# A second ring of whole tiles in a mixture-of-experts stage, and one register read for four steps

**Trace summary.** The page is one execution under the profiler, slowest core; times in us unless marked ns, Lnnn a source line. Parts: engine busy times, 40 slices in busy tenths (PEclk is TensorE's granted clock), DMA queues, the critical chain, the costliest instruction groups (busy, mean ns, idle before and its releaser), DMA issues.

```text
span 444.3 us, 12192 instructions
## 1 busy us (share of the span) xinstructions
PE 358.0 (81%) x3638; PEld 264.4 (60%) x3639; DVE 281.9 (63%) x824; ACT 239.0 (54%) x910; POOL 211.7 (48%) x242
## 2 busy tenths in 40 slices
PE   5789999999999999999888765989888898982000
PEld 3656866687777777777665432976555566650000
DVE  3335453477788787778877777776565565651596
ACT  2263764586786868778682222545454554540035
POOL 7222232132755737476574364677555565655000
PEclk9799999999999999999896965999999999997555
DMA  6411526026354363625461126465444555533994
GB/s 181 120 49 22 166 54 162 25 60 162 110 154 154 108 173 118 184 71 143 155 207 56 61 84 179 156 190 135 124 130 144 150 149 155 159 124 107 399 374 142
DMA packets 58800, 62.17 MB, mean 140 GB/s; under 512 B 16312, under 2 KB 51471, under 8 KB 58763
## 3 DMA queue, kind: packets, MB, share of 16 engines
q1 hardware_dynamic: 51851, 44.37, 35.6%
q0 software_dynamic: 6912, 17.35, 10.9%
HBM read 33.83 MB, written 25.26 MB: 133 GB/s over the span
## 4 chain that ended last, share of the span: by engine, by line
PE 38%; issue 17%; DVE 13%; POOL 12%; SPq 12%; DMA 4%; ACT 2%; POOLq 1%; ACTq 0%; DVEq 0%
SPq L466 9%; POOL pb L553 6%; POOL rows L564 6%; PE bank_m L1051 4%; PE bank_t L728 3%; PE bank_s L718 3%; PE bank_m L685 3%; PE bank_o L745 2%; PE bank_m L1030 2%; PE bank_m L694 2%; PE bank_s L989 2%; PE bank_t L1030 2%; DMA keys_sb<-parts 2%; SPq L311 1%; PE bank_m L677 1%
## 5 line engine op out<-in xcount | busy, mean ns | idle before, releaser
L553 POOL TENSOR_TENSOR pb<-pb,rs 128x512 f32<-128x512 f32 (+1 forms) x64 | 59.7, 933 | 112.9 <-DVE rs L1348 112.7
L1105 ACT ACTIVATE pb<-bank_s,mx 128x128 f32<-128x128 f32 (+1 forms) x256 | 87.0, 354 | 16.6 <-DVE mx L1341 15.9
L564 POOL DMA_INDIRECT rows<-xs,slot x56 | 55.5, 991 | 24.7 <-issue 13.9
L1114 ACT ACTIVATE pt<-bank_t 128x512 f32<-128x512 f32 (+1 forms) x64 | 38.4, 600 | 40.8 <-PE bank_t L728 40.6
L1105 ACT ACTIVATION_READ_ACCUMULATOR pb<-bank_s,mx 128x1 f32 x256 | 52.8, 206 | 0.0
L728 PE MATMUL bank_t<-ident,pb 128*128 128x128 f32 (+1 forms) x256 | 41.3, 285 | 6.3 <-POOL pb L553 4.5
L602 POOL DMA_INDIRECT parts<-qx,xs x34 | 33.4, 983 | 23.4 <-DVE qx L1723 15.0
L1341 DVE TENSOR_REDUCE mx<-bank_s 128x4 f32<-128x512 f32 (+1 forms) x64 | 38.7, 607 | 7.5 <-PE bank_s L718 7.5
L718 PE MATMUL bank_s<-kt,qx 64*128 64x128 f32 (+1 forms) x512 | 37.3, 283 | 1.5 <-DMA qx<-qt 1.4
L718 PEld LDWEIGHTS bank_s<-kt,qx 64*128 64x128 f32 x512 | 36.5, 200 | 2.6 <-DMA qx<-qt 1.9
L728 PEld LDWEIGHTS bank_t<-ident,pb 128*128 128x128 f32 (+1 forms) x256 | 27.9, 136 | 14.0 <-issue 5.9
(11 more groups left out here) (254 smaller groups left out, 877.8 us busy)
## 6 DMA issues: line engine op xcount, KB each, us to landing
rows<-pad_rows SPq DMA_DIRECT2D x8, 516.0 KB, 6.9
xs<-rows SPq DMA_DIRECT2D x64, 64.5 KB
keys_sb<-in_L_ffn_keys SPq DMA_DIRECT2D x16, 256.0 KB, 3.2
values_sb<-in_L_ffn_values SPq DMA_DIRECT2D x8, 512.0 KB, 5.8
keys_sb<-parts SPq DMA_DIRECT2D x8, 512.0 KB, 7.2
values_sb<-parts SPq DMA_DIRECT2D x8, 512.0 KB, 13.2
xg<-rows SPq DMA_DIRECT2D x32, 64.5 KB
wqkv_sb<-rows SPq DMA_DIRECT2D x32, 64.5 KB
```

The costliest lines, as they stand in the source:

```text
L553: pool.tensor_tensor(out=p3, in0=p3, in1=rs[u][:].unsqueeze(2).broadcast_to([P, GP, kw]), op=ALU.mult)\
L564: pool.indirect_dma_start(rows_dram, bass.IndirectOffsetOnAxis(ap=slot_of(b)[:, n:n + 1], axis=0), xs_of(b)[:, t, k, :], None).then_inc(la ...
L1105: ins = act.activation(pb[u][:, f], bank_s[u][:, f], ACT.Exp, bias=mx[u][:, a:a + 1], accum_out=rsum[u][:, a:a + 1])
L1114: act.activation(pt[g % 2][0:kw, :], bank_t[0:kw, :], ACT.Copy).then_inc(pt_done, 1)
```

**Old kernel.**

- time, median of 3 runs: 445.63 us (444.27 to 446.12)
- profiled execution's own time: 446.11 us
- span of the profiled execution: 444.3 us, mean granted TensorE clock 0.915
- PE (TensorE matmul) busy: 358.0 us, 81%
- DVE (VectorE) busy: 281.9 us, 63%
- ACT (ScalarE) busy: 239.0 us, 54%
- POOL (GpSimd) busy: 211.7 us, 48%
- scatters of results, L602, GpSimd: mean 983 ns
- chain that ended last: PE 38%, issue 17%, DVE 13%, POOL 12%, SyncE's queue 12%
- the stretch 300 to 340 us: PE busy 35.57, DVE 23.05, ACT 20.70, POOL 24.59 of 40 us

**Reference program.**

```python
xt = x.reshape(-1, D)                                   # 2048 x 256
gates = sigmoid(einsum('nd,ed->ne', xt, expert_sel))    # 32 experts
sel_val, sel_idx = top_k(gates, 4)
gate_full = zeros_like(gates).at[arange(N)[:, None], sel_idx].set(sel_val)
scores = relu(einsum('nd,edf->nef', xt, keys)) * gate_full[:, :, None]
out = einsum('nef,efv->nv', scores, values)
x = layernorm(x + out)
```

**Change tried.** The first 16 steps, not 8, have whole tiles: a first ring of 16 tiles as before, and a second of 16 from the final counts. There remain 24 steps of halves, 96 halves. A third table is made: VectorE computes the second ring's where that of the halves was (18 linked operations, not 15), and that of the halves between the two rings. TensorE reads ten values of a packed list of experts once for four steps of halves, in place of four values twice in each step; ScalarE reads two values, not four.

```diff
-    NHALF = P
-    NP2 = FULL // 2 + NHALF // 4
+    NHALF = 96
+    NFULL = FULL
+    NP2 = NFULL + NHALF // 4
+    SECOND_STEPS = 18
...
-        tabs = [sb("full_tab", [1, 2, FULL], I32), sb("half_tab", [1, 2, NHALF], I32)]
+        tabs = [sb("full_tab", [1, 2, FULL], I32), sb("second_tab", [1, 2, FULL], I32)]
+        half_rows = sb("half_rows", [1, NHALF], I32)
+        half_exps = sb("half_exps", [1, 2, NHALF // 2], I32)
...
             w(sp, tables, 2)
             w(sp, scattered_last, 16 * TB * TOPK)
-            halves_of_ring(1)
-            with sp.Fori(2, NP2 // XRING) as m:
+            for k in range(0, XRING, 2):
+                r = table(sp, 0, XRING + k, NE * SEG - P)
+                rows_of(1, k, r[0:2])
+                rows_of(1, k + 1, r[2:4])
+            w(sp, tables, 3)
+            halves_of_ring(2)
+            with sp.Fori(3, NP2 // XRING) as m:
                 halves_of_ring(m)
...
+            def first_experts(m, steps):
+                return entries(pe, half_exps[:, 0], ((m - 2) * XRING + steps[0]) * 2, 2 * len(steps), NE - 1)
+
             turn_rows(0, 0)
-            pe.wait_ge(table_step, FULL_STEPS + TABLE_STEPS)
+            pe.wait_ge(table_step, FULL_STEPS + SECOND_STEPS)
+            turn_table(FULL)
+            for s in range(1, XRING + 2):
+                tiles(s, 0, XRING)
+            pe.wait_ge(table_step, FULL_STEPS + SECOND_STEPS + TABLE_STEPS)
             turn_table(NHALF)
-            for k in range(1, XRING + 2):
-                tiles(k)
-            w(pe, tables, 2)
-            for k in range(XRING):
-                half_tiles(1, k)
-            with pe.Fori(2, NP2 // XRING) as m:
-                for k in range(XRING):
-                    half_tiles(m, k)
+            for s in range(XRING, NFULL + 2):
+                tiles(s, XRING, NFULL)
+            w(pe, tables, 3)
+            es = first_experts(2, range(0, 3))
+            for k in range(4):
+                half_tiles(2, k, 0, es)
+            es = first_experts(2, range(2, 7))
+            for k in range(4, XRING):
+                half_tiles(2, k, 2, es)
+            with pe.Fori(3, NP2 // XRING) as m:
+                for half in range(0, XRING, 4):
+                    es = first_experts(m, range(half - 2, half + 3))
+                    for k in range(half, half + 4):
+                        half_tiles(m, k, half - 2, es)
...
             turned_rows(0, 0)
-            keep_table(1, NHALF)
+            keep_table(1, FULL)
             for k in range(1, XRING):
                 tiles(0, k, 0, XRING)
             for k in range(2):
                 tiles(1, k, 0, XRING)
+            half_table()
+            keep_halves()
             for k in range(XRING):
-                tiles(1, k, XRING, NP2)
+                tiles(1, k, XRING, NFULL)
+            for k in range(2):
+                tiles(2, k, XRING, NFULL)
+            for k in range(XRING):
+                tiles(2, k, NFULL, NP2)
```

More of the change, by code:

```diff
@@ L45, in decoder_layer @@
     HR = P // 2
-    NHALF = P
-    assert NHALF * HR >= (B * S * TOPK - FULL * P) + NE * (HR - 1)
-    NP2 = FULL // 2 + NHALF // 4
+    NHALF = 96
+    assert NHALF * HR >= (B * S * TOPK - 2 * FULL * P) + NE * (HR - 1)
+    assert B * S * TOPK - NE * (P - 1) > 2 * FULL * P
+    NFULL = FULL
+    NP2 = NFULL + NHALF // 4
     RING = 4
@@ L306, in table, with entries @@
         def table(eng, of, i, most):
-            first = isinstance(i, int) and i < XRING
-            tab = tabs[0 if first else 1][:, of]
-            at = i * 2 if first else (i - XRING) * 4
+            return entries(eng, tabs[i // XRING][:, of], i % XRING * 2, 4, most)
+        def entries(eng, tab, at, n, most):
             return nc.values_load_multi_w_load_instructions(
-                tab[0:1, bass.ds(at, 4)], engines=(eng.engine,), min_val=0, max_val=most,
+                tab[0:1, bass.ds(at, n)], engines=(eng.engine,), min_val=0, max_val=most,
                 skip_runtime_bounds_check_because="the table's entries are in range for any counts")[1]
@@ L461, in halves_of_ring @@
                 for k in range(XRING):
-                    r = table(sp, 0, m * XRING + k, NE * SEG - HR)
+                    r = entries(sp, half_rows, (m * XRING + k - NFULL) * 4, 4, NE * SEG - HR)
                     w(sp, y_sent[k], m * 32)
@@ L601, in send @@
                 for j in range(2):
+                    if isinstance(m, int) and m * XRING + k == NFULL and j == 1:
+                        for n in range(XRING):
+                            w(pool, y_sent[n], 32 * 2 + 16 * (n == k))
                     pool.indirect_dma_start(parts_dram, bass.IndirectOffsetOnAxis(ap=xg[k][:, j, D:D + 1].bitcast(U32), axis=0),
@@ L608, in _ @@
             for k in range(XRING):
-                if k == 4:
-                    for n in range(4, XRING):
-                        w(pool, y_sent[n], 32)
                 send(1, k)
-            with pool.Fori(2, NP2 // XRING) as m:
+            for k in range(XRING):
+                send(2, k)
+            with pool.Fori(3, NP2 // XRING) as m:
                 for k in range(XRING):
@@ L984, in turn_rows @@
                 i, u = m * XRING + k, k % 2
-                pe.wait_ge(xg_in[k], m * 64 + 32)
+                pe.wait_ge(xg_in[k], m * 64 if not isinstance(m, int) or m > 0 else 32)
                 w(pe, gx_copied, i - 1)
@@ L1014, in _, with half_hidden @@
             bank_ht = [bank_o, bank_s[2]]
-            def half_hidden(m, k):
-                i, u, n = m * XRING + k, k % 2, (m - 1) * XRING + k
-                es = table(pe, 1, i, NE - 1)
+            def half_hidden(m, k, es):
+                i, u, n = m * XRING + k, k % 2, (m - 2) * XRING + k
                 pe.wait_ge(gx_copied, i + 1)
@@ L1027, in half_hidden @@
                         for h in range(2):
-                            keys = keys_sb[:, bass.ds(es[2 * j], 1), c, :].rearrange("p a f -> p (a f)") if h == 0 else \
+                            keys = keys_sb[:, bass.ds(es[j], 1), c, :].rearrange("p a f -> p (a f)") if h == 0 else \
                                 expert_keys[u][:].rearrange("p j (c f) -> p j c f", c=DC)[:, j, c, :]
@@ L1035, in turn_hidden @@
             def turn_hidden(m, k):
-                u, n = k % 2, (m - 1) * XRING + k
+                u, n = k % 2, (m - 2) * XRING + k
                 pe.wait_ge(hr_ready, n + 1)
@@ L1048, in half_products @@
                     for h in range(2):
-                        values = values_sb[:, bass.ds(es[2 * j], 1), :].rearrange("p a v -> p (a v)") if h == 0 else \
+                        values = values_sb[:, bass.ds(es[j], 1), :].rearrange("p a v -> p (a v)") if h == 0 else \
                             expert_values[k % RING][:, j, :]
@@ L1053, in half_products, with tiles, half_tiles @@
                 last.then_inc(y_done, 1)
[L1055 to L1063, removed]
+            def tiles(s, start=0, stop=NFULL):
+                if start <= s < stop:
+                    turn_rows(s // XRING, s % XRING)
+                if start <= s - 1 < stop:
+                    hidden((s - 1) // XRING, (s - 1) % XRING)
+                if start <= s - 2 < stop:
+                    products((s - 2) // XRING, (s - 2) % XRING)
+            def half_tiles(m, k, first, es):
                 before = (m if k >= 1 else m - 1, (k - 1) % XRING)
@@ L1068, in half_tiles, with of @@
                 known = isinstance(s, int)
+                def of(step):
+                    return es[2 * (step - first):2 * (step - first) + 2]
                 if not known or s < NP2:
                     turn_rows(m, k)
[L1071 to L1075, removed]
+                if not known or NFULL <= s - 1 < NP2:
+                    half_hidden(*before, of(k - 1))
@@ L1076, in half_tiles @@
+                if not known or s - 2 >= NFULL:
+                    half_products(*third, of(k - 2))
+                if not known or NFULL <= s - 1 < NP2:
                     turn_hidden(*before)
+            def first_experts(m, steps):
+                return entries(pe, half_exps[:, 0], ((m - 2) * XRING + steps[0]) * 2, 2 * len(steps), NE - 1)
             turn_rows(0, 0)
-            pe.wait_ge(table_step, FULL_STEPS + TABLE_STEPS)
-            turn_table(NHALF)
-            for k in range(1, XRING + 2):
-                tiles(k)
@@ L1089, in _ @@
+            es = first_experts(NP2 // XRING, range(-2, 0))
             for k in range(2):
-                half_tiles(NP2 // XRING, k)
+                half_tiles(NP2 // XRING, k, -2, es)
         @block.scalar
@@ L1248, in _ @@
             weights_of_ring(RING)
+            w(act, tables, 2)
+            weights_of_ring(2 * RING)
+            weights_of_ring(3 * RING)
+            w(act, tables, 3)
             bank_ht = [bank_o, bank_s[2]]
             def keep_hidden(m, k):
-                i, u, n = m * XRING + k, k % 2, (m - 1) * XRING + k
+                i, u, n = m * XRING + k, k % 2, (m - 2) * XRING + k
```

(54 more changed lines are left out.)

**Effect.** The kernel now needs 0.52% less time.

The changed kernel takes 441.83 us (median of 20 runs, 439.45 to 446.79); the kernel before, run beside it 20 times, 444.15 us. The ratio is 0.9948 with a 95% interval of 0.9929 to 0.9968: about 2.3 us faster. The two profiled executions took 446.11 us before and 441.39 us after, so this pair shows 4.7 us, twice the difference of the medians: the profiled execution of before was 2.0 us slower than its median.

What follows compares the result with a forecast made beforehand. TensorE was taken as the bound where the change acts; -8.6 (whole tiles) - 3.5 (rarer reads, fewer row loads) + 6.9 (wait between rings) + 0.5 (longer table) = -4.7 us, giving 441.0 us, range 437.5 to 445.0.

Steps and rivals of the forecast that it cites:

- That TensorE is the bound where the change acts: Premise for the steps of whole tiles and halves: TensorE sets the pace, 2.09 us a whole step, 3.28 us a halves step.
- The reads: In the 24 remaining halves steps, one TensorE read of ten values per four steps and fewer row loads save 3.5 us.
- The ring: Eight steps of halves become whole tiles at 2.2 us instead of 3.28 us, removing 8.6 us before added costs.
- the empty stretch: Between the two whole-tile rings TensorE waits for the third table, its turn, copies and a refill: about 6.9 us added.
- The 0.5 us for three more operations in the second table: Three more linked operations on VectorE in the second table lengthen the path by 0.5 us.
- The base: Time of the kernel before from which the 4.7 us gain was taken: 445.63 us, median of three runs.
- The other side: GpSimd's scatters hold the second whole-tile steps at 2.6 us, clock drops, halves stay 3.28 us: about 449 us; slower 0.11.

**Why the prediction held for the time but not for its reasons.**

The prediction was 441.0 us with a range of 437.5 to 445.0 and a chance of 0.68 for faster by over 0.5%. The kernel took 441.83 us, 0.5% under the 444.15 us of the kernel before. The forecast gain of 4.7 us was twice the measured 2.3 us: the second ring of whole tiles was to bring 1.2 us net, the rarer register reads of TensorE 3.5 us.

**The main cause.** The kernel gained 2.3 us and not 4.7 because TensorE's rarer reads brought about 1 us instead of 3.5; the second ring brought about what it was priced at, 1.4 us by the ratio when it was alone. The reads fell short for two reasons. First, SyncE issues the row loads, and a step of halves (tiles of two experts each) needs four issues of 0.47 us, with their gaps 0.65 us each, and a read of four row numbers: 3.12 us. Rows do not come faster when TensorE does. Second, one read of ten values kept TensorE for about 1.1 us, so that three steps in four took it 2.7 us and the fourth 3.9: 3.0 us on average where it had been 3.05. With the second ring and TensorE's old reads the kernel took 443.64 us (ratio 0.9968, 0.9925 to 1.0012), with the new reads and one ring 443.61 us (0.9977, 0.9951 to 1.0002), with both 441.83 us (0.9948, 0.9929 to 0.9968). That SyncE paces the changed kernel is shown by lengthening its step alone: a second read of 0.31 us in each of 24 steps cost about 8.3 us (448.92 us, ratio 1.0134). Lightening it moved the time the other way: one read of sixteen row numbers for four steps gave 438.93 us, ratio 0.9875, and there TensorE, at 3.08 us a step, was the bound again.

**That TensorE is the bound where the change acts.** This is the premise that failed. It held in the later part of the kernel before, where the chain of waits goes from product to product; in the earlier part of the halves, up to about 344 us, even there it ran through SyncE's issues. The prediction named these loads as part of the difference between 3.05 and 3.28 us and did not price them. Two queues of nearly the same pace, 3.05 and 3.12 us, had to be priced both. With the new reads and one ring, SyncE issued its last load of rows at 391.7 us, as late as in the kernel before (391.9).

**The reads: 24 steps, 0.15 us less each, 3.5 us.** This is the term of the sum that failed. With both changes it was worth 0.9 us by the ratios on top of the ring (1.8 us by the medians), with one ring 1.0 us, and by the intervals neither is told from nothing. In the traces TensorE did get a little quicker: without its waits for late rows it took 3.05 us a step in the changed kernel and 3.11 us with the ring and the old reads, but the waits for late rows rose from 0.7 us to 2.5 us. The average step came down from 3.28 to 3.16 us, near the forecast 3.13, but that is no sign for the reads: with the ring and the old reads it was 3.14 us (in an execution 2.3 us faster than its kernel's median), with the new reads and one ring 3.30 us (in one 2.6 us slower). Why the halves behind a second ring are shorter on average was not found.

**The ring: eight steps at 2.2 instead of 3.28 us, less 6.9 us for the empty stretch.** This held. The first hidden product of the second ring started at 301.61 us (forecast 301.6), the stretch took 8.74 us (forecast 9.1), a step 2.21 us, and 4.44 us led to the halves (forecast 4.5). The eight steps thus cost 24.2 us, 3.03 each: little under the 3.14 to 3.28 us of those they replaced. The net, forecast at 1.2 us, was worth 2.0 us in the two traces and 1.4 us by the ratio with the ring alone, whose interval reaches from 3.3 us less to 0.5 us more. Computing the table of halves during the first ring cut TensorE's wait for it from 4.40 to 1.06 us and gave 439.54 us in 4 runs, ratio 0.9884 (0.9857 to 0.9912), so the empty stretch, in which TensorE waits between the rings, did cost time. The 0.5 us for three more operations in the second table did not show: its turning on TensorE began at 276.17 us, in the kernel before at 276.11. The last hidden product of the first ring did come 0.36 us later, from one group of hidden products that took 1.41 us instead of 1.06 at a lower mean granted clock (0.71 instead of 1.00 from 279.7 to 281.1 us).

**The base.** The forecast gain was taken from 445.63 us, the median of three runs; twenty gave 444.15. The trace of before was of an execution of 446.11 us. That the time came out within 0.8 us is luck: the gain was forecast 2.4 us too large, from a base 1.5 us too high, and the two offset each other.

**The other side.** The prediction's way to a slower kernel was to give 449 us: scatters holding the second ring at 2.6 us a step, a lower clock, halves at 3.28 us. The ring ran at 2.21 us. The lower clock did come, but briefly: behind the wait of 4.40 us the granted clock was 0.50 from 301.5 to 303.7 us, the lower of its two levels, and the first group of hidden products took 2.08 us where the later ones took 1.06; from 304.6 us on it was 1.00. Where the wait was 1.06 us, that first group took 1.16 us. So the slower kernel did not come about.

The Trainium skill, DMA: Bandwidth & Descriptors, section on issuing engines not being separate DMA queues, says that issuing from several engines saves only the sequencer's time, "which is usually small relative to the DMA itself". In this kernel that time is the pace: 0.65 us an issue, 96 issues, beside a landing time of about 2.6 us that eight buffers hide. No run here issued the loads from a second engine, so what that would save is not shown.

**What to carry to other kernels.**

When a step is fed by a queue of issues, price the queue per step (issues times the distance between two starts, plus the register reads) beside the compute engine, before taking anything off that engine; where the two are within a few per cent, as here, a cut in one alone brought 1 us and a cut in both some 3 us more. A cheaper kind of step that needs a table of its own is worth its saving less the drain, the table and the refill, and the table's chain belongs under the steps before it. A rarer read of more values is worth the engine time it frees less its own length, which grew with the values here. When an experiment undoes or doubles a register read, look in the trace at the count and the length of the reads before the time is believed.

**What was not expected of the hardware.**

- The length of a register read depends on more than how many values it has. Four values from an unpacked table took 0.30 us on SyncE, 0.31 on ScalarE and 0.33 on TensorE. Two values from the packed list took ScalarE 0.50 us at the median in the changed kernel and 0.63 us where SyncE read sixteen row numbers at once; sixteen from the list of row numbers took SyncE 1.05 us. TensorE's seven reads, five of them of ten values, took 1.09 us at the median, and 1.28 us in a repeat of the same kernel. Four values from the packed list, half of them from an offset that is no multiple of four, took TensorE 0.58 us at the median and up to 1.29 us, and the kernel 450.78 us instead of 443.64 us. That the offset is the cause fits the gaps at every second step, but the run changed the list as well. The Trainium skill, DMA: Bandwidth & Descriptors, section on latency and other measured facts, has a floor of about 600 ns for such a load; here the measured 0.30 us decides.
- Reads on TensorE hold up its matmuls. Each of the five reads of ten values in the changed kernel stands ahead of a wait of 0.8 to 1.75 us that ends 0.2 to 0.4 us after the read. The reads of four values show as longer groups instead: eight products with values took 1.04 to 1.08 us with them, 0.86 us in a step without a read.
- A load of 64 rows took SyncE longer to issue than one of 128. From the changed kernel's instructions on the tile of loaded rows (ns, least, median, most), first halves, then whole tiles:

```profile
L471 SPq DMA_DIRECT2D xs<-rows x48: 468/468/1502, 323.8 to 388.2; - x48
...
L462 SPq DMA_DIRECT2D xs<-rows x8: 332/333/336, 298.4 to 307.1; - x8
```

So a step of halves needs four issues of 0.47 us where a whole one needs two of 0.33 us. Why was not tried.
